# A graph network on one core: the add of a finished block's sums moves from VectorE to GpSimd, and the layer's factor into the second edge weight and bias

## The chip, the cores and the metric

One core of a Trainium2 chip. The metric is the time of one execution on the device in microseconds, as the median over runs. TensorE multiplies matrices, VectorE, ScalarE and GpSimd work on elements, SyncE starts the transfers. The engines run on their own and meet at semaphores.

## The reference

Rows of 3125 nodes with 64 values each go through three dense graph parts (not touched here) and then five layers that work on 53125 edges:

```python
h = jnp.maximum(_layernorm(x, axis=-1), 0.0)
x = x + _L3_gnn_ref(h, edge_index, edge_attr_32, ...)

# _L3_gnn_ref, with x = h and 5 layers
for l in range(W1.shape[0]):
    h = _leaky(x @ W1[l] + b1[l]) @ W2[l] + b2[l]
    e = _leaky(edge_attr @ We1[l] + be1[l]) @ We2[l] + be2[l]
    msg = h[src] * e * dot_scale[l]
    agg = jax.ops.segment_sum(msg, dst, num_segments=n)
    out = x + agg * res_w[l]
    mu = jnp.mean(out, axis=-1, keepdims=True)
    var = jnp.mean(jnp.square(out - mu), axis=-1, keepdims=True)
    x = (out - mu) * jax.lax.rsqrt(var + LN_EPS) * ln_g[l] + ln_b[l]
```

The factor of a layer is the product dot_scale[l] * res_w[l]. It can stand at the sums or at e, that is at We2 and be2.

## The kernel before

The nodes lie in 25 blocks of 128 (NB). The edges are sorted into 656 tiles of 128 edges each, by the block of their target and the block of their source; bucket_order() makes the list. All tiles with one target block that follow each other are a pass. A layer has four runs of passes: 8 near-near (9 tiles each), 17 far-near (8 tiles), 8 near-far (17 tiles), 17 far-far (18 tiles, the last a few less), so 50 passes a layer and 250 in all. A step works on 8 tiles (UNIT), so a layer has 82 steps and the stage 410.

One step s, with the line of each operation:

- TensorE: edge_rows (L1419, the second edge weight WE2), gather (L1440, 24 matmuls), on every second step hidden_edges for two steps (L1408), scatter_rows of step s-2 (L1460), which sums a pass in PSUM.
- VectorE: take_sums (L2113) if a pass ended three steps before, leaky_edges (L2086), e_sum (L2072, which adds the bias BE2), product (L2080), add_sums (L2129) if there was a take_sums, then the work on node groups. In layer 0 there is no e_sum but hot_targets (L2097) and hot_second_half (L2106).
- ScalarE: bias_edges (L944), mid_part of step s-1 (L955), high_part of step s (L950).
- GpSimd: rest (L771), low_part (L776), and for node groups weigh_rows and keep_rows (L792, L798). In layer 0 also cast_sources (L784, L787).

The values of a message are split into three bf16 parts: high_part, rest, mid_part, low_part, in this order between ScalarE and GpSimd. Each engine's order is a loop over s written out by hand; nothing is moved by a scheduler. product waits for rest of two steps before; scatter_rows waits for low_part.

take_sums adds the three parts of a pass's sums into block_sum, a tile with two buffers, and waits until the add_sums of two passes before is done (block_out). add_sums multiplies by RW (the layer's factor) and adds to the rows: X1 for the first pass of a block in a layer, H for the second. The places are set by these lines:

```python
taken_at[l * STEPS + t // UNIT + 3] = l * len(PASSES) + a
v.wait_ge(scatter_done, l * STEPS + PASSES[a][1] // UNIT + 1)
wait(v, block_out, at - 1)
```

In the near-near and far-near passes (steps 4 to 28 of a layer) there is a take at every step; after that at every second or third.

unit_weights() runs on VectorE before the stage. It clears the unused halves of the weights, splits the bias into parts (bias_parts), and then sets edge_weights_ready, for which TensorE waits before its first instruction of the stage. The product of res_w and dot_scale (L1758) comes behind that.

Of the kernel before, what the change touches and what calls it, by code (L numbers as in the profile page):

```python
# [6 lines left out]
NODES, D, EDGES, ED, LAYERS = 3125, 64, 53125, 32, 5  # L7
P = 128
NB = -(-NODES // P)
# [29 lines left out]
NODE_GROUPS = ((0, 8), (8, 14), (14, 20), (20, 25))  # L39
# [5 lines left out]
UNIT = 8  # L45
STEPS = SLOTTED // UNIT
# [30 lines left out]
def gnn_program(nc, x, src_t, dst_t, dst_r, attr_t, attr_rows, w_self1, w_neigh1, b_1, w_self2, w_neigh2, b_2,  # L77
# [6 lines left out]
    with ctx:  # L84
# [6 lines left out]
        def bc(ap, axis, n):  # L91

            a = ap.unsqueeze(axis)
            shape = list(a.shape)
            shape[axis] = n
            return a.to_broadcast(shape)
# [51 lines left out]
        H = carve([P, NB, D])  # L148
# [343 lines left out]
        def groups_at(step):  # L492

            return [(m, step - (m // 4 * STEPS + NODE_AT[m % 4])) for m in range(4 * LAYERS)]

        def loads_by(q):

            return 16 * len([k for k in range(PAIRED, q + 1) if k % RING == q % RING])
# [171 lines left out]
        def _(pool):  # L670
# [94 lines left out]
            def bucket_edges():  # L765

                def rest(u):
                    pool.wait_ge(high_done, u + 1)
                    wait(pool, mid_done, u - 1)
                    wait(pool, low_done, u - 1)  # L770
                    nc.gpsimd.tensor_tensor(rest_u[:, u % 2, :, :], msg_u[:, u % 2, :, :], parts_u[:, u % 3, :, 0, :],  # L771
                                            ALU.subtract).then_inc(rest_done, 1)

                def low_part(u):
                    pool.wait_ge(mid_done, u + 1)
                    nc.gpsimd.tensor_tensor(parts_u[:, u % 3, :, 2, :], rest_u[:, u % 2, :, :],  # L776
                                            parts_u[:, u % 3, :, 1, :], ALU.subtract).then_inc(low_done, 1)

                def cast_sources(q):
                    pool.wait_ge(slot_rows_in[q % HELD], 16 * (q // HELD + 1))  # L780
                    wait(pool, src_spread, 4 * (q - HELD + 1))
                    wait(pool, attr_turned, q - 1)
                    for r in range(2):
                        nc.gpsimd.tensor_copy(  # L784
                            packed[:, q % 2, :, 2 * ED * r:2 * ED * (r + 1)].rearrange("p j (h w) -> p j h w", h=2),
                            slot_rows[:, q % HELD, r * UNIT:(r + 1) * UNIT, 0:ED].rearrange("p (j h) w -> p j h w", h=2))
                    nc.gpsimd.tensor_copy(src_bf[:, q % HELD, :], slot_rows[:, q % HELD, :, ED]).then_inc(src_cast, 1)  # L787

                def weigh_rows(m):
                    k, b, n = group_of(m)  # L790
                    pool.wait_ge(rows_scaled, m + 1)
                    nc.gpsimd.tensor_tensor(X1[:, b, :], normed[:, b, :], bc(LG[:, k - 1, :], 1, n), ALU.mult)\  # L792
                      .then_inc(rows_weighed, 1)

                def keep_rows(m):
                    k, b, n = group_of(m)
                    pool.wait_ge(rows_weighed, m + 1)
                    nc.gpsimd.tensor_tensor(X1[:, b, :], X1[:, b, :], bc(LB[:, k - 1, :], 1, n), ALU.add)\  # L798
                      .then_inc(rows_kept, 1)

                def add_rows(m):
                    _, b, _ = group_of(m)
                    pool.wait_ge(rows_kept, m + 1)
                    nc.gpsimd.tensor_tensor(X[:, b, :], X[:, b, :], X1[:, b, :], ALU.add).then_inc(rows_added, 1)

                for s in range(-8, ALL_STEPS + 10):
                    if s % 2 == 0 and s // 2 + 4 < PAIRED:
                        cast_sources(s // 2 + 4)
                    if 0 <= s < ALL_STEPS:
                        rest(s)  # L810
                        low_part(s)
                    for m, t in groups_at(s):
                        if m == 4 * LAYERS - 1:
                            continue
                        if t == 7:
                            weigh_rows(m)
                        if t == 8:
                            keep_rows(m)
                        if t == 9 and m >= 4 * (LAYERS - 1):
                            add_rows(m)  # L820
# [748 lines left out]
        def _(v):  # L1569
            steps = [0]  # L1570

            def link(ins):

                steps[0] += 1
                ins.then_inc(dve, 1)
                v.wait_ge(dve, steps[0])
# [134 lines left out]
            def program(wide):  # L1711
# [36 lines left out]
                def unit_weights():  # L1748

                    for r in range(4):  # L1750
                        rows_of = slice(ED * r, ED * (r + 1))
                        link(V.memset(W1Z[rows_of, :, r // 2, 1 - r % 2, :], 0.0))
                        link(V.memset(W1Z[rows_of, :, 1 - r // 2, :, :], 0.0))
                    for r in range(2):
                        link(V.memset(WE2[D * r:D * (r + 1), :, 1 - r, :], 0.0))
                    bias_parts()
                    v.sem_inc(edge_weights_ready, 1)
                    link(V.tensor_tensor(RW[:, :], RW[:, :], DS[:, :], ALU.mult))  # L1758

                def edge_weights():  # L1760

# [304 lines left out]
                def edge_layers():  # L2066
# [47 lines left out]
                                        sums_ps[:, at % 2, :].rearrange("p (k d) -> p d k", k=3), AX.X, ALU.add)\  # L2114
                         .then_inc(block_taken, 1)

                    def add_sums(at):
                        l, a = divmod(at, len(PASSES))
                        c = PASSES[a][0]
                        v.wait_ge(block_taken, at + 1)  # L2120
                        if a < NB:
                            for g, (b0, b1) in enumerate(NODE_GROUPS):
                                if l > 0 and b0 == c:
                                    v.wait_ge(rows_kept, 4 * (l - 1) + g + 1)
                            before = X1
                        else:
                            v.wait_ge(block_out, at - NB + 1)
                            before = H
                        V.scalar_tensor_tensor(H[:, c, :], block_sum[:, at % 2, :], RW[:, l:l + 1], before[:, c, :],  # L2129
                                               ALU.mult, ALU.add).then_inc(block_out, 1)  # L2130

                    def total_rows(m):
                        k, b, _ = group_of(m)
                        done = max(a for a, (c, _) in enumerate(PASSES) if b.start <= c < b.stop)
# [56 lines left out]
                        v.wait_ge(rows_added, 3)  # L2191
                        V.tensor_tensor(X[:, b, :], X[:, b, :], X1[:, b, :], ALU.add).then_inc(rows_added, 1)

                    taken_at = {}
                    for l in range(LAYERS):
                        for a, (_, t) in enumerate(PASSES):
                            taken_at[l * STEPS + t // UNIT + 3] = l * len(PASSES) + a
                    for s in range(-2, ALL_STEPS + 12):
                        if s in taken_at:
                            take_sums(taken_at[s])  # L2200
                        if 0 <= s + 2 < ALL_STEPS:
                            leaky_edges(s + 2)
                        if STEPS <= s + 1 < ALL_STEPS:
                            e_sum(s + 1)
                        if 0 <= s + 1 < STEPS:
                            hot_targets(s + 1)
                        if 0 <= s < ALL_STEPS:
                            product(s)
                        if 0 <= s + 2 < STEPS:
                            hot_second_half(s + 2)  # L2210
                        if s in taken_at:
                            add_sums(taken_at[s])
                        for m, t in groups_at(s):
                            if t == 0:
                                total_rows(m)
                            if t == 1:
                                centre_rows(m)
                            if t == 3:
                                power_rows(m)
                            if t == 5:  # L2220
                                invert_rows(m)
                            if t == 6:
                                scale_rows(m)
                            if m >= 4 * (LAYERS - 1):
                                if t == 7 and m == 4 * LAYERS - 1:
                                    last_rows(m)
                                continue
                            if t in (12, 14):
                                leaky_group(m, (t - 12) // 2)
                            if t == 16:  # L2230
                                sum_group(m)
                            if t == 18:
                                rest_group(m)
                            if t == 20:
                                low_group(m)
# [166 lines left out]
```

## Time and profile before

| | |
|---|---|
| median of 3 runs | 2345.05 us |
| lowest and highest | 2337.07 and 2346.7 us |
| the profiled execution | 2338.44 us |
| its span | 2336.6 us |
| TensorE busy | 1971.2 us, 84% |
| VectorE busy | 1826.7 us, 78% |
| GpSimd busy | 1573.8 us, 67% |
| ScalarE busy | 1149.0 us, 49% |

The profile's page gives busy time per engine over the whole span. The stage of the edges runs from about 834 us to the end; its layers start (first L771 of each) near 834, 1238, 1511, 1783 and 2055 us. Busy time of VectorE and GpSimd holds time in which an instruction had started and stood still; so a duration far above the smallest of its kind is partly a wait. An idle time is given with what ended it.

### The profile page before, as it was taken

How to read it: one execution, taken by the hardware profiler on the slowest of the kernel's cores; microseconds unless marked ns; L12 is line 12 of the kernel's file. 1: busy time of each engine (PE TensorE's matmuls, PEld its weight loads, DVE VectorE, ACT ScalarE, POOL GpSimd, SP SyncE). 2: the span in 40 equal slices, each digit the busy share in tenths (PEclk: the TensorE clock that was granted, in tenths of full speed). 3: DMA queues.
4: the chain of work that ended last, by engine and by line, in shares of the span. 5: the costliest groups of instructions: out<-in, count | busy, mean ns of one | idle time of the engine just before them, and what ended most of it. 6: DMA issues, size and time to landing. Idle time of an engine off the chain costs nothing.

```text
span 2336.6 us, 62436 instructions
## 1 busy us (share of the span) xinstructions
PE 1971.2 (84%) x23587; PEld 1639.4 (70%) x23588; DVE 1826.7 (78%) x3056; ACT 1149.0 (49%) x1992; POOL 1573.8 (67%) x1444
## 2 busy tenths in 40 slices
PE   2466589659779388888879999999999999999996
PEld 0234489659769266766768888888887887888885
DVE  8888896682442679878878988898888978898886
ACT  3577401111110277777765555555555555555553
POOL 1577777227773057777656777777777777777776
PEclk9998799879889699999999999999999999999998
DMA  6121121002110123333324343333433333333332
GB/s 242 23 27 25 24 29 27 11 3 30 23 27 12 48 94 112 117 116 109 102 93 140 116 130 112 122 118 123 128 114 119 118 128 116 117 123 123 123 123 57
DMA packets 229870, 207.10 MB, mean 89 GB/s; under 512 B 135939, under 2 KB 144387, under 8 KB 228587
## 3 DMA queue, kind: packets, MB, share of 16 engines
q1 hardware_dynamic: 216299, 196.33, 28.3%
q0 software_dynamic: 13312, 7.27, 1.4%
q8 instruction: 169, 2.77, 0.5%
q14 instruction: 90, 0.74, 0.1%
HBM read 151.39 MB, written 52.13 MB: 87 GB/s over the span
## 4 chain that ended last, share of the span: by engine, by line
PE 35%; POOL 34%; DVE 14%; ACT 9%; issue 7%; DMA 1%; POOLq 1%; DVEq 0%; SPq 0%; ACTq 0%
POOL adj L771 15%; POOL adj L776 15%; PE agg_ps L1212 12%; ACT adj L955 7%; PE e_ps L1419 5%; PE agg_ps L1440 4%; PE agg_ps L1460 3%; PE z_ps L1408 3%; POOL adj L784 2%; PE agg_ps L1194 2%; DVE X L1815 2%; DVE outs L1893 1%; PE agg_ps L1185 1%; PE agg_ps L1187 1%; PE e_ps L1228 1%
## 5 line engine op out<-in xcount | busy, mean ns | idle before, releaser
L776 POOL TENSOR_TENSOR adj<-adj 128x512 bf16<-128x512 f32 x410 | 506.1, 1234 | 322.3 <-ACT adj L955 322.3
L742 POOL DMA_INDIRECT slots<-staged,slot_at x416 | 435.3, 1046 | 193.0 <-issue 130.2
L771 POOL TENSOR_TENSOR adj<-adj 128x512 f32<-128x512 f32 x410 | 529.8, 1292 | 8.5 <-ACT adj L950 8.1
L955 ACT ACTIVATE adj<-adj 128x512 bf16<-128x512 f32 x410 | 258.8, 631 | 517.5 <-POOL adj L771 515.6
L1419 PE MATMUL e_ps<-adj 128*128 128x128 f32 x3280 | 448.7, 280 | 6.3 <-DVE adj L2072 3.4
L1419 PEld LDWEIGHTS e_ps<-adj 128*128 128x128 f32 x3280 | 407.3, 193 | 36.1 <-issue 30.7
L2086 DVE SCALAR_TENSOR_TENSOR adj<-adj 128x512 f32<-128x512 f32 x410 | 394.2, 961 | 4.5 <-ACT adj L944 4.5
L1212 PE MATMUL agg_ps<-parts,adj 128*128 128x194 bf16 (+1 forms) x3750 | 336.9, 252 | 67.2 <-ACT parts L1122 67.2
L1212 PEld LDWEIGHTS agg_ps<-parts,adj 128*128 128x128 bf16 (+1 forms) x3750 | 329.9, 101 | 70.0 <-ACT parts L1122 68.1
L1460 PEld LDWEIGHTS agg_ps<-adj 128*128 128x128 fp8e4 x3280 | 260.1, 98 | 168.5 <-issue 157.6
L1440 PE MATMUL agg_ps<-adj 128*128 128x64 bf16 x9840 | 377.3, 193 | 0.0
L1440 PEld LDWEIGHTS agg_ps<-adj 128*128 128x128 fp8e4 x9840 | 363.0, 98 | 3.9
L1460 PE MATMUL agg_ps<-adj 128*128 128x192 bf16 x3280 | 348.3, 248 | 11.0 <-POOL adj L776 11.0
L2080 DVE TENSOR_TENSOR adj<-agg_ps,adj 128x512 f32<-128x512 f32 x410 | 281.1, 686 | 57.3 <-PE agg_ps L1440 46.7
L1408 PE MATMUL z_ps<-adj 64*128 64x512 f32 x820 | 277.0, 651 | 11.4 <-DMA adj<-turned_attr 10.0
L944 ACT ACTIVATE adj<-z_ps,adj 128x512 f32<-128x512 f32 x410 | 275.7, 672 | 7.4 <-PE z_ps L1408 7.4
L2072 DVE TENSOR_TENSOR adj<-e_ps,adj 128x512 f32<-128x512 f32 x328 | 224.7, 685 | 53.4 <-PE e_ps L1419 52.9
L950 ACT ACTIVATE adj<-adj 128x512 bf16<-128x512 f32 x410 | 252.7, 616 | 18.9 <-DVE adj L2080 18.8
L1109 ACT ACTIVATE turned_rows<-z_ps 128x512 f32<-128x512 f32 (+1 forms) x42 | 23.1, 550 | 322.7 <-PE z_ps L1220 322.7
L1913 DVE TENSOR_REDUCE cat<-agg_ps 128x256 f32<-128x768 f32 (+1 forms) x42 | 36.6, 872 | 184.4 <-PE agg_ps L1212 183.7
L2113 DVE TENSOR_REDUCE adj<-agg_ps 128x64 f32<-128x192 f32 x250 | 87.8, 351 | 115.3 <-PE agg_ps L1460 114.2
L1091 ACT ACTIVATE adj<-agg_ps 128x500 f32 x208 | 127.6, 613 | 50.8 <-PE agg_ps L1194 26.3
(291 smaller groups left out, 2259.6 us busy)
## 6 DMA issues: line engine op xcount, KB each, us to landing
adj<-turned_attr SPq DMA_DIRECT2D x164, 256.0 KB, 3.0
adj<-hot_sources SPq DMA_DIRECT2D x164, 256.0 KB, 3.7
adj<-hot_targets_in SPq DMA_DIRECT2D x164, 256.0 KB, 2.7
slots<-cat SPq DMA_DIRECT2D x8, 1394.0 KB, 18.0
adj<-slots SPq DMA_DIRECT2D x41, 272.0 KB, 3.5
turned_attr<-adj SPq DMA_DIRECT2D x41, 256.0 KB, 3.5
hot_sources<-adj SPq DMA_DIRECT2D x41, 256.0 KB, 2.0
hot_targets_in<-adj SPq DMA_DIRECT2D x41, 256.0 KB, 2.5
```

The costliest lines, as they stand in the source:

```text
L742: nc.gpsimd.indirect_dma_start(out=slots, out_offset=bass.IndirectOffsetOnAxis(ap=slot_at[:, t:t + 1], axis=0), in_=staged[:, k % 2, j, :] ...
L771: nc.gpsimd.tensor_tensor(rest_u[:, u % 2, :, :], msg_u[:, u % 2, :, :], parts_u[:, u % 3, :, 0, :], ALU.subtract).then_inc(rest_done, 1)
L776: nc.gpsimd.tensor_tensor(parts_u[:, u % 3, :, 2, :], rest_u[:, u % 2, :, :], parts_u[:, u % 3, :, 1, :], ALU.subtract).then_inc(low_done, 1)
L944: nc.scalar.activation(y_u[:, n % 2, :], z_ps[:, n % 2, :], ACT.Identity, bias=BE1[:, l:l + 1]).then_inc(y_done, 1)
L955: nc.scalar.activation(parts_u[:, n % 3, :, 1, :], rest_u[:, n % 2, :, :], ACT.Copy)\
L1212: last = nc.tensor.matmul(agg_ps[0:m, at:at + PW], adj[:, c, lo:lo + m], parts[:, c, :], start=c == 0, stop=c == NB - 1)
L1408: nc.tensor.matmul(z_ps[:, n % 2, :], W1Z[rows_of, l, u % 2, :, :], attr_u[rows_of, q % RING, :], start=True, stop=True).then_inc(z_done, 1)
L1419: last = nc.tensor.matmul(edge_ps[:, j * P:(j + 1) * P], act_u[:, n % 2, j * P:(j + 1) * P], WE2[:, l, :, :], start=l > 0, stop=True, skip ...
L1440: last = nc.tensor.matmul(g_ps[:, k, :], hot_src[:, q % RING * 2 + u % 2, k, :], Hp[:, b, r, :], start=r == 0, stop=r == 2)
L1460: last = nc.tensor.matmul(sums_ps[:, at % 2, :], hot_dst[:, q % RING * 2 + u % 2, k, :], parts_u[:, n % 3, k, :, :], start=first, stop=ends)
L2080: V.tensor_tensor(msg_u[:, n % 2, :, :], g_ps[:, :, :], e_u[:, n % 2, :, :], ALU.mult)\
L2086: V.scalar_tensor_tensor(act_u[:, n % 2, :], y_u[:, n % 2, :], 0.1, y_u[:, n % 2, :], ALU.mult, ALU.max).then_inc(act_done, 1)
```

## The change

add_sums is taken out of VectorE's order and put into GpSimd's, behind low_part of the same step, and is a plain add there. The factor of the layer is multiplied once into WE2 and BE2 in unit_weights, ahead of bias_parts and of the flag. take_sums stays on VectorE, with its wait for block_out.

```diff
@@ GpSimd, bucket_edges
+                def add_sums(at):
+                    l, a = divmod(at, len(PASSES))
+                    c = PASSES[a][0]
+                    pool.wait_ge(block_taken, at + 1)
+                    if a < NB:
+                        for g, (b0, _) in enumerate(NODE_GROUPS):
+                            if l > 0 and b0 == c:
+                                pool.wait_ge(rows_kept, 4 * (l - 1) + g + 1)
+                        before = X1
+                    else:
+                        pool.wait_ge(block_out, at - NB + 1)
+                        before = H
+                    nc.gpsimd.tensor_tensor(H[:, c, :], block_sum[:, at % 2, :], before[:, c, :], ALU.add)\
+                      .then_inc(block_out, 1)
...
                         rest(s)
                         low_part(s)
+                    if s in taken_at:
+                        add_sums(taken_at[s])
@@ VectorE, unit_weights
+                    link(V.tensor_tensor(RW[:, :], RW[:, :], DS[:, :], ALU.mult))
+                    for l in range(LAYERS):
+                        link(V.tensor_scalar(WE2[:, l, :, :], WE2[:, l, :, :], RW[:, l:l + 1], None, ALU.mult))
+                    link(V.tensor_tensor(BE2[:, :, :], BE2[:, :, :], bc(RW[:, :], 2, D), ALU.mult))
                     bias_parts()
                     v.sem_inc(edge_weights_ready, 1)
-                    link(V.tensor_tensor(RW[:, :], RW[:, :], DS[:, :], ALU.mult))
@@ VectorE, edge_layers
-                        V.scalar_tensor_tensor(H[:, c, :], block_sum[:, at % 2, :], RW[:, l:l + 1], before[:, c, :],
-                                               ALU.mult, ALU.add).then_inc(block_out, 1)
...
                         if 0 <= s + 2 < STEPS:
                             hot_second_half(s + 2)
-                        if s in taken_at:
-                            add_sums(taken_at[s])
```

GpSimd, in the far-near passes of layer 1, before (L771 is rest, L776 low_part, L792 and L798 belong to a node group):

```order
L792 TENSOR_TENSOR X<-adj 128x320
L771 TENSOR_TENSOR adj<-adj 128x512
L776 TENSOR_TENSOR adj<-adj 128x8x64
L798 TENSOR_TENSOR X<-X,adj 128x320
L771 TENSOR_TENSOR adj<-adj 128x512
L776 TENSOR_TENSOR adj<-adj 128x8x64
```

And after, where the same operations have the lines 776, 781, 812 and 818, and L796 is add_sums:

```order
L812 TENSOR_TENSOR X<-adj 128x320
L776 TENSOR_TENSOR adj<-adj 128x512
L781 TENSOR_TENSOR adj<-adj 128x8x64
L796 TENSOR_TENSOR adj<-adj,X 128x64
L818 TENSOR_TENSOR X<-X,adj 128x320
L776 TENSOR_TENSOR adj<-adj 128x512
```

An add stands behind each second subtraction, between two steps and ahead of the node group's operation.

VectorE, at one step of the same passes, before (L2113 is take_sums, L2086 leaky_edges, L2072 e_sum, L2080 product, L2129 add_sums, L2177 a node group's):

```order
L2113 TENSOR_REDUCE adj<-agg_ps 128x64
L2086 SCALAR_TENSOR_TENSOR adj<-adj 128x512
L2072 TENSOR_TENSOR adj<-e_ps,adj 128x512
L2080 TENSOR_TENSOR adj<-agg_ps,adj 128x512
L2129 SCALAR_TENSOR_TENSOR adj<-adj,X 128x64
L2177 TENSOR_TENSOR cat<-cat,adj 128x5x64
```

After, with the lines 2138, 2111, 2097, 2105 and 2187:

```order
L2138 TENSOR_REDUCE adj<-agg_ps 128x64
L2111 SCALAR_TENSOR_TENSOR adj<-adj 128x512
L2097 TENSOR_TENSOR adj<-e_ps,adj 128x512
L2105 TENSOR_TENSOR adj<-agg_ps,adj 128x512
L2187 TENSOR_TENSOR cat<-cat,adj 128x5x64
```

The add is gone from between the product and the next step, and nothing else has changed its place.

VectorE, at the end of unit_weights, after the change (L1778 to L1781 are the three new lines, L1761 to L1768 bias_parts):

```order
L1777 MEMSET adj 64x5x64 x2
L1778 TENSOR_TENSOR adj<-adj 128x5
L1780 TENSOR_SCALAR adj<-adj 128x128 x5
L1781 TENSOR_TENSOR adj<-adj 128x320
L1761 MEMSET adj 128x160
L1762 CAST adj<-adj 128x320
```

Seven instructions now stand between the last clearing and bias_parts; before, the 128x5 product was behind the flag and the other six didn't exist.

## Rows read from the trace of the kernel before

**Rows 1.** Engines by stretch: stretch, its us, busy us (instructions), clock, DMA share, GB/s

```profile
core 0: us, PE busy (x) PEld busy (x) DVE busy (x) ACT busy (x) POOL busy (x), PEclk, DMA share, GB/s
1255.50:1329.20 73.70, 73.18 (x953) 60.06 (x953) 70.10 (x124) 41.80 (x76) 58.13 (x46) 1.00 0.37 120
...
1238.20:1510.90 272.70, 270.27 (x3536) 222.69 (x3534) 237.40 (x388) 155.57 (x276) 210.46 (x172) 1.00 0.38 120
```

**Rows 2.** Waits of GpSimd in layers 1 to 4: us, times, longest

```profile
POOL adj L776 <- ACT adj L955: 242.4, 327, 0.7
POOL adj L771 <- ACT adj L950: 4.0, 6, 0.8
```

**Rows 3.** Chain of waits, a stretch on TensorE: start us, us, what

```profile
1404.52 0.68 PE agg_ps L1460 x8
...
1410.57 0.68 PE agg_ps L1460 x8
```

**Rows 4.** Timeline of VectorE, far-near passes of layer 1: start us, us, engine, line

```profile
1318.30 0.96 DVE L2129 SCALAR_TENSOR_TENSOR adj<-adj,X 128x64 f32<-128x64 f32 x1
...
1319.98 0.36 DVE L2113 TENSOR_REDUCE adj<-agg_ps 128x64 f32<-128x192 f32 x1 [0.33 <-PE agg_ps L1460]
1320.26 1.29 DVE L2086 SCALAR_TENSOR_TENSOR adj<-adj 128x512 f32<-128x512 f32 x1
...
1322.08 0.68 DVE L2080 TENSOR_TENSOR adj<-agg_ps,adj 128x512 f32<-128x512 f32 x1
```

**Rows 5.** Timeline of GpSimd and ScalarE (L950), the same stretch

```profile
1318.09 1.08 POOL L771 TENSOR_TENSOR adj<-adj 128x512 f32<-128x512 f32 x1
1319.91 1.09 POOL L776 TENSOR_TENSOR adj<-adj 128x512 bf16<-128x512 f32 x1 [0.74 <-ACT adj L955]
1320.96 1.54 POOL L771 TENSOR_TENSOR adj<-adj 128x512 f32<-128x512 f32 x1
...
1319.74 0.61 ACT L950 ACTIVATE adj<-adj 128x512 bf16<-128x512 f32 x1
```

**Rows 6.** Timelines of VectorE and GpSimd, last far-near take of layer 4

```profile
2145.68 0.34 DVE L2113 TENSOR_REDUCE adj<-agg_ps 128x64 f32<-128x192 f32 x1
...
2146.42 1.16 POOL L776 TENSOR_TENSOR adj<-adj 128x512 bf16<-128x512 f32 x1 [0.74 <-ACT adj L955]
```

**Rows 7.** Timelines of VectorE and GpSimd, near-far passes of layer 2

```profile
1613.54 0.27 DVE L2129 SCALAR_TENSOR_TENSOR adj<-adj 128x64 f32<-128x64 f32 x1
1613.73 0.68 DVE L2086 SCALAR_TENSOR_TENSOR adj<-adj 128x512 f32<-128x512 f32 x1
...
1610.78 1.09 POOL L776 TENSOR_TENSOR adj<-adj 128x512 bf16<-128x512 f32 x1 [0.74 <-ACT adj L955]
1611.83 1.54 POOL L771 TENSOR_TENSOR adj<-adj 128x512 f32<-128x512 f32 x1
1614.11 1.25 POOL L776 TENSOR_TENSOR adj<-adj 128x512 bf16<-128x512 f32 x1 [0.74 <-ACT adj L955]
...
1617.15 1.09 POOL L776 TENSOR_TENSOR adj<-adj 128x512 bf16<-128x512 f32 x1 [0.74 <-ACT adj L955]
```

**Rows 8.** Groups of GpSimd by form: count, busy us, mean ns, idle before

```profile
L798 POOL TENSOR_TENSOR X<-X,adj 128x320 f32<-128x320 f32 x4 | 3.0, 748 | 0.0
...
L738 POOL TENSOR_TENSOR adj<-adj,X 128x72 bf16<-128x72 bf16 x1 | 0.3, 323 | 0.0
```

**Rows 9.** Waits of TensorE from 780 to 850 us

```profile
PE agg_ps L1471 <- DVEq L1757: 12.9, 1, 12.9
```

**Rows 10.** Timeline of VectorE at the end of unit_weights

```profile
809.31 0.49 DVE L1743 TENSOR_TENSOR adj<-adj 128x320 f32<-128x320 f32 x1
...
811.11 0.17 DVE L1758 TENSOR_TENSOR adj<-adj 128x5 f32<-128x5 f32 x1
```

**Rows 11.** Line 2129 by stretch, layer 0: its us, busy us (instructions)

```profile
834.00:1238.00 404.00, 35.30 (x49) 0.98 0.35 111
```

**Rows 12.** Timelines of VectorE and GpSimd, far-near passes of layer 0

```profile
901.67 0.69 DVE L2129 SCALAR_TENSOR_TENSOR adj<-adj,X 128x64 f32<-128x64 f32 x1
902.29 0.34 DVE L2113 TENSOR_REDUCE adj<-agg_ps 128x64 f32<-128x192 f32 x1
...
906.98 1.14 DVE L2129 SCALAR_TENSOR_TENSOR adj<-adj,X 128x64 f32<-128x64 f32 x1
...
911.94 0.35 DVE L2113 TENSOR_REDUCE adj<-agg_ps 128x64 f32<-128x192 f32 x1
...
903.03 1.16 POOL L776 TENSOR_TENSOR adj<-adj 128x512 bf16<-128x512 f32 x1 [0.74 <-ACT adj L955]
```

More of the change, by code:

```diff
@@ L494, in groups_at @@
             return [(m, step - (m // 4 * STEPS + NODE_AT[m % 4])) for m in range(4 * LAYERS)]
+        taken_at = {}
+        for l in range(LAYERS):
+            for a, (_, t) in enumerate(PASSES):
+                taken_at[l * STEPS + t // UNIT + 3] = l * len(PASSES) + a
         def loads_by(q):
@@ L1755, in unit_weights @@
                         link(V.memset(WE2[D * r:D * (r + 1), :, 1 - r, :], 0.0))
+                    link(V.tensor_tensor(RW[:, :], RW[:, :], DS[:, :], ALU.mult))
+                    for l in range(LAYERS):
+                        link(V.tensor_scalar(WE2[:, l, :, :], WE2[:, l, :, :], RW[:, l:l + 1], None, ALU.mult))
+                    link(V.tensor_tensor(BE2[:, :, :], BE2[:, :, :], bc(RW[:, :], 2, D), ALU.mult))
                     bias_parts()
                     v.sem_inc(edge_weights_ready, 1)
-                    link(V.tensor_tensor(RW[:, :], RW[:, :], DS[:, :], ALU.mult))
                 def edge_weights():
@@ L2115, in take_sums @@
                          .then_inc(block_taken, 1)
[L2117 to L2128, printed above, removed]
-                        V.scalar_tensor_tensor(H[:, c, :], block_sum[:, at % 2, :], RW[:, l:l + 1], before[:, c, :],
-                                               ALU.mult, ALU.add).then_inc(block_out, 1)
                     def total_rows(m):
@@ L2192, in last_rows @@
                         V.tensor_tensor(X[:, b, :], X[:, b, :], X1[:, b, :], ALU.add).then_inc(rows_added, 1)
[L2194 to L2197, printed above, removed]
                     for s in range(-2, ALL_STEPS + 12):
```

## The prediction

> **What bounds the kernel now.** I read the waits of GpSimd first, then the engines by stretch, then the timelines of two stretches, and last the chain of waits. The change lives in the edge stage, 410 steps that take two thirds of the span. Each step is a ring: TensorE gathers, VectorE multiplies (L2080), ScalarE casts (L950), GpSimd subtracts (L771), ScalarE casts again (L955), GpSimd subtracts again (L776), TensorE scatters two steps later. In layers 1 to 4 GpSimd is idle at L776 327 times, 242.4 us in all, 0.74 us each, and at L771 6 times, 4.0 us in all [rows 2]. The first is no slack: it is the time ScalarE takes between the two subtractions of one step. So GpSimd starts the next step as soon as it ends the last. TensorE is as full: 270.27 of 272.70 us in layer 1, 73.18 of 73.70 in a part of it [rows 1]. On TensorE alone a pair of steps takes 6.05 us, from one scatter to the next but one [rows 3]; GpSimd alone would take 5.75 a pair: four subtractions of 1.09 [rows 5] less the 0.04 by which each start runs ahead of the end before, and two gaps of 0.74. The real pair is 6.4 to 6.7.
>
> The difference is on GpSimd. A subtraction takes 1.09 us, or 1.54 when VectorE's leaky step (L2086) was waiting at its start [rows 4, 5]. There the leaky step, 0.68 by itself, shows 1.29: it waited for the L776 that ran, got in ahead of L771 and held L771 up by 0.45. The small add that the change moves (L2129) doesn't do this: in the rows it stands at 0.96 us beside an L771 that takes its plain 1.08 [rows 4, 5]. It waits for GpSimd and ends in ScalarE's gap. The Trainium skill ("SBUF — State Buffer", section "Who interferes with whom") calls this an exclusive lock between a VectorE instruction with two SBUF inputs and a GpSimd one that reads SBUF, the later one blocked until the first ends. Taking 250 such instructions off VectorE speaks by that rule for a gain on GpSimd, which the rows above do not bear out; it is the third rival.
>
> **The change part by part.**
>
> *Set-up.* TensorE waits 12.9 us for the flag that follows the edge weights [rows 9], so what is put ahead of it counts in full: the 128x5 product 0.17, a 128x320 product 0.49 [rows 10], and five scalings of 128x128, which I put between those two, at 0.25; with 0.04 after each for the link it is 0.17 + 0.49 + 5 x 0.25 + 7 x 0.04 = **+2.2 us**, bounds 1.8 and 3.4 from 0.17 and 0.49 for the five. The 0.17 that leaves the place behind the flag gives nothing back, since VectorE then waits for the first edge rows.
>
> *A new instruction on GpSimd, 250 times.* The trace has no 128x64 add there. The nearest rows are 128x320 at 0.748 and 128x72 at 0.323 [rows 8]. The line through 0.748 and the 1.09 of 512 columns gives 0.29 at 64; the smaller row is bf16 and may hold a wait. I take 0.25, that is 0.21 from start to start, bounds 0.15 and 0.33. The Trainium skill ("GPSIMD Engine Reference", section "Engine selection") puts a two-input operation at about twice VectorE's time, which for L2129's 0.27 would be 0.54; by it the sum below would be some 60 us higher.
>
> *A new wait on VectorE.* The sums have two buffers, so take number n waits for add n-2. Before, that add was VectorE's own. Now it stands on GpSimd behind L776 of its step. In the near-near and far-near passes there is a take at every step, so VectorE at step s waits for GpSimd to have ended step s-2. Today it doesn't have to: the take starts at 1319.98, and the L776 of that step ends at 1319.91 + 1.09 = 1321.00 [rows 4, 5]. Of 23 such takes in each of layers 1 to 4 all 92 start 0.76 to 1.9 us before that end; in the last the take is at 2145.68 and L776 ends at 2147.58 [rows 6]. Behind the take VectorE has queued the leaky step, the sum and the product on which ScalarE, GpSimd and TensorE depend.
>
> I work the new ring out from the end of the add of step s-2 as zero. The take starts at 0.05; the leaky step asks at 0.32, but L771 of s-1 holds until 1.05; it passes and ends at 1.60 (0.55 after, as 1319.91 + 1.09 to 1320.26 + 1.29 shows); the product starts 0.53 later [rows 4] and ends at 2.80, ScalarE's cast (0.61) at 3.5. GpSimd meanwhile: gap to 1.79, L776 to 2.88, add to 3.05, and then waits for the cast until 3.58. The next take starts at 3.10, its leaky step takes 3.37 to 4.05, now with GpSimd idle, so L771 of s starts at 3.58 but runs only from 4.05 to 5.10; its ScalarE gap ends at 5.84, L776 at 6.93, the add at 7.1. The pair takes 7.1. Today it takes 73.7 us for 22 steps, 6.70 [rows 1]. TensorE's 6.05 fits in. So +0.4 for each of 46 pairs, **+18 us**; if VectorE's delay is hidden after all it is 0, if both steps of a pair lose what one does it is some 0.9, +41.
>
> *The node groups in the same stretch.* The 6.70 holds work of the former layer's node groups, two operations on GpSimd and a dozen on VectorE; the 7.1 doesn't. GpSimd's two count in full, 0.75 each [rows 8]. Most of VectorE's is hidden in the 1.9 us that it waits before the second take (5.25 to 7.15 in the ring above); I charge 1 us for the rest, 2.5 a layer: **+10 us**, bounds 0 and 20.
>
> *The other passes,* 27 in each of layers 1 to 4. Two takes are two or more steps apart there and the new wait has long been met. A pair takes 6.37: L776 at 1610.78 to L776 at 1617.15 [rows 7]. The next L771 is stretched to 1.54 and the L776 after it to 1.25. L2129 stands between product and leaky step (1613.54, 1613.73). Without it the leaky step starts 0.19 sooner and is over when L776 starts: 0.16 back; the add costs 0.21. Net +0.05 for each of 108, **+5 us**; bounds: the whole 0.21, +23, or every pair down to TensorE's 6.05, some -34.
>
> *Layer 0.* VectorE sheds 35.3 us of L2129 [rows 11], long because it waits for GpSimd. But its take at 902.29 would have to wait for L776, 903.03 + 1.16, and the add: +2.1. By the same hand method the pair stays at its 9.65 (902.29 to 911.94 [rows 12]): the 0.69 and 1.14 of L2129 go and the 2.1 comes, and half of the last is met by waits for GpSimd that fall away. The 25 other passes may give 0.1 each: **-3 us**, bounds -20 and +12.
>
> Sum: 2 + 18 + 10 + 5 - 3 = **+32 us** on the profiled execution's 2338.4, which gives 2371. That execution is at the low end of the runs shown (2337 to 2347, median 2345), so I add half the gap of 6.6: **2374 us**. About 0.5% (12 us) is what a measurement of this kernel can tell from no change, 2333 to 2357.
>
> **The rivals.**
>
> *No change, 0.20.* The adds fall into time in which GpSimd would have waited for TensorE, which is 99% busy; the set-up and a few us remain: 2338 + 2 + 3 is 2343, up to 2350. For it: TensorE's busy share. Against: GpSimd's 6 short waits at L771.
>
> *Slower by more, 0.17.* The add is 0.33 or more and the leaky step gets ahead of it as it gets ahead of L771 now, so each pass costs 0.33 to 0.45 in layers 1 to 4 and the group work lies open: 200 x 0.12 more than above and +10, 2405.
>
> *Faster, 0.13.* This is the other side. With L2129 gone the leaky step starts while ScalarE holds the gap, and no longer meets L771. It decides if the stretch of 0.45 vanishes in more than half the pairs: then 27 x 4 / 2 pairs or so and more fall toward 6.05, -30 with layer 0 at -15, against +10 of the rest: 2310. Against it: in the rows the stretched L771 follows a leaky step that comes from a take that waited for TensorE, not for L2129 (1611.83 [rows 7]).
>
> *That the change doesn't do what it says, under 0.01:* the order lists show the add behind L776 in each step with a take.
>
> **How the numbers follow.** The forecast has 0.50: bounds of its terms reach from about 2350 to 2400. The range takes in no change and most of the worse case and leaves out the gain: 2336 to 2410. Faster by over 0.5%: 0.12. Within: 0.18 (no change, and the low edge of the forecast). Slower: 0.70.
>
> **What would show it.** In the profile of the changed kernel: GpSimd waits at the first subtraction for ScalarE's first cast many times in layers 1 to 4, in the first 28 steps, not 6 times; VectorE's take waits for GpSimd's add; that stretch takes some 78 us for 22 steps, not 73.7; the new add shows about 0.25 us; layers 1 to 4 take 279 to 281 us, not 272; the near-far pair 6.4. I am wrong if the take waits for the add and the stretch isn't longer, if the add takes 0.5, or if layer 0 moves by over 15 us.

## The result and the profile after

The changed kernel takes 2394.99 us (median of 4 runs, 2392.28 to 2396.24), the kernel before 2342.49 on the same chips: a ratio of 1.0224, 95% interval 1.0202 to 1.0245. It is slower by some 52 us; 32 were forecast. The profiled execution took 2394.32 us with a span of 2392.6, 56 more than the span before.

In the changed kernel the lines have moved: on GpSimd the first subtraction is L776 and the second L781 (771 and 776 before), the add L796, the cast of sources L804 and L807 (784, 787). On VectorE the take is L2138 (2113), the leaky step L2111 (2086), the product L2105 (2080), hot_targets L2122 (2097). On ScalarE the cast behind the product is L972 (950), the one between the subtractions L977 (955).

The page's first part, busy us (share) xinstructions:

```profile
span 2392.6 us, 62441 instructions
...
PE 1985.6 (83%) x23587; PEld 1646.7 (69%) x23588; DVE 1724.4 (72%) x2812; ACT 1150.7 (48%) x1992; POOL 1603.8 (67%) x1694
```

VectorE lost 102 us of busy time and GpSimd gained only 30, and still the kernel is longer. The engines by stretch answer to [rows 1]: the same 22 steps of layer 1, and layer 1:

```profile
1273.60:1354.60 81.00, 73.13 (x967) 60.39 (x966) 61.03 (x102) 44.06 (x78) 60.40 (x69) 1.00 0.33 109
1251.60:1535.10 283.50, 273.16 (x3537) 223.86 (x3535) 218.02 (x338) 156.45 (x276) 217.76 (x222) 1.00 0.35 116
```

In the first row TensorE does the same 73.1 us of work in 81.0 us instead of 73.7. The clock granted to it is 1.00, the upper level of 2.4 GHz, before and after. The waits in layers 1 to 4 (us, times, longest) tell who holds it up:

```profile
POOL adj L781 <- ACT adj L977: 242.4, 327, 0.8
POOL adj L776 <- ACT adj L972: 17.1, 43, 0.7
...
DVE adj L2138 <- PE agg_ps L1482: 92.1, 62, 2.9
DVE adj L2138 <- POOL adj L796: 85.7, 89, 1.9
```

The first row is that of [rows 2], unchanged: GpSimd waits there for ScalarE's cast between its two subtractions. GpSimd's wait at the first subtraction has gone from 4.0 us in 6 times to 17.1 in 43. The last row is new: the take waits for GpSimd's add 89 times. One pair of steps in that stretch, VectorE and then GpSimd (start us, us):

```profile
1329.02 0.36 DVE L2138 TENSOR_REDUCE adj<-agg_ps 128x64 f32<-128x192 f32 x1 [0.44 <-POOL adj L796]
1329.30 0.68 DVE L2111 SCALAR_TENSOR_TENSOR adj<-adj 128x512 f32<-128x512 f32 x1
...
1333.11 0.36 DVE L2138 TENSOR_REDUCE adj<-agg_ps 128x64 f32<-128x192 f32 x1 [1.53 <-POOL adj L796]
1333.38 1.22 DVE L2111 SCALAR_TENSOR_TENSOR adj<-adj 128x512 f32<-128x512 f32 x1
...
1327.57 1.09 POOL L781 TENSOR_TENSOR adj<-adj 128x512 bf16<-128x512 f32 x1 [0.74 <-ACT adj L977]
1328.62 0.30 POOL L796 TENSOR_TENSOR adj<-adj,X 128x64 f32<-128x64 f32 x1
1329.32 1.60 POOL L776 TENSOR_TENSOR adj<-adj 128x512 f32<-128x512 f32 x1 [0.40 <-ACT adj L972]
1331.67 1.09 POOL L781 TENSOR_TENSOR adj<-adj 128x512 bf16<-128x512 f32 x1 [0.74 <-ACT adj L977]
1332.72 0.29 POOL L796 TENSOR_TENSOR adj<-adj,X 128x64 f32<-128x64 f32 x1
1332.97 1.08 POOL L776 TENSOR_TENSOR adj<-adj 128x512 f32<-128x512 f32 x1
1334.79 1.09 POOL L781 TENSOR_TENSOR adj<-adj 128x512 bf16<-128x512 f32 x1 [0.74 <-ACT adj L977]
```

It is the ring of the prediction: one take waits 1.53 us and its leaky step then stands behind L776; the other waits 0.44, its leaky step stretches L776 to 1.60, which itself came 0.40 late. L781 to the next L781 but one is 1334.79 - 1327.57 = 7.22 us for a pair of steps, where the ring worked out gave 7.1.

The set-up, and what an add takes (min/median/max in ns):

```profile
PE agg_ps L1493 <- DVEq L1783: 15.2, 1, 15.2
...
L796 POOL TENSOR_TENSOR adj<-adj,X x125: 290/297/615, 858.1 to 2204.8; 128x64 f32<-128x64 f32 x125
```

TensorE's wait for the flag is 15.2 where it was 12.9 [rows 9]. An add is 0.297 us, and the next instruction starts 0.25 to 0.26 after it.

Where the 56 us of the span come from, by the starts of the first subtractions: 2.4 before the first; 11.0 in layer 0, of which 9.4 lie in steps 6 to 28; 43.3 in layers 1 to 4, of which 27.5 lie in steps 6 to 28; 0.6 less at the end. Of the 11.0 only the 9.4 are firm: what is left of layer 0 takes anything from 296 to 302 us in the kernels below that keep four places for slots and the cast where it was. The piece that the prediction has wrong is layer 0. There VectorE, SyncE and GpSimd show (rows of three timelines):

```profile
907.48 0.74 DVE L2131 TENSOR_SCALAR adj<-agg_ps,lane 128x512 fp8e4<-128x512 f32 x1
911.33 0.36 DVE L2138 TENSOR_REDUCE adj<-agg_ps 128x64 f32<-128x192 f32 x1 [3.11 <-POOL adj L796]
911.61 1.22 DVE L2111 SCALAR_TENSOR_TENSOR adj<-adj 128x512 f32<-128x512 f32 x1
912.74 1.22 DVE L2122 TENSOR_TENSOR adj<-iota_lo,adj 128x1024 fp8e4<-128x1024 f32 x1
...
904.01 0.38 SPq L614 DMA_DIRECT2D adj<-slots  x1
...
914.41 0.38 SPq L614 DMA_DIRECT2D adj<-slots  x1
...
907.20 0.74 POOL L804 COPY adj<-adj 128x256 f32<-128x256 f32 x2 [2.44 <-DMA adj<-slots]
...
908.05 1.09 POOL L776 TENSOR_TENSOR adj<-adj 128x512 f32<-128x512 f32 x1
909.89 1.09 POOL L781 TENSOR_TENSOR adj<-adj 128x512 bf16<-128x512 f32 x1 [0.74 <-ACT adj L977]
910.93 0.30 POOL L796 TENSOR_TENSOR adj<-adj,X 128x64 f32<-128x64 f32 x1
```

The take waits 3.11 us, not the 2.1 that I had put down. Read as a ring it closes, and I call it ring R. The slots are rows of edge data that a transfer brings into one of four places (HELD); a place comes free when GpSimd's cast and VectorE's hot_targets have read it. The load of slots is issued at 904.01 (SPq L614 is SyncE), GpSimd waits for it at its cast until 907.20, then come both subtractions and the add to 911.23, the take, the leaky step and hot_targets to 913.96, and hot_targets frees the place for the next load, which is issued at 914.41. That is 10.40 us for a pair, where the pair took 9.65 [rows 12]. SyncE's own waits from 850 to 960 us name hot_targets; the transfer that waits there (L646) is the one just ahead of the load in SyncE's order:

```profile
SPq L646 <- DVE adj L2122: 27.7, 10, 2.8
```

### The profile page after: what moved, and what is told of

It reads as the page before. It is cut to its first block, busy times and chain, and to the rows that moved or that the text cites. A ratio compares the mean times of both kernels' runs of the same rounds, so it can differ in the third digit from the quotient of the medians.

```text
span 2392.6 us, 62441 instructions
## 1 busy us (share of the span) xinstructions
PE 1985.6 (83%) x23587; PEld 1646.7 (69%) x23588; DVE 1724.4 (72%) x2812; ACT 1150.7 (48%) x1992; POOL 1603.8 (67%) x1694
## 4 chain that ended last, share of the span: by engine, by line
POOL 37%; PE 21%; issue 17%; DVE 15%; ACT 8%; DMA 1%; POOLq 1%; DVEq 0%; SPq 0%; ACTq 0%
POOL adj L776 18%; PE agg_ps L1234 13%; POOL adj L781 12%; ACT adj L977 6%; POOL adj L796 3%; POOL adj L804 2%; PE agg_ps L1216 2%; DVE X L1840 2%; PE agg_ps L1207 1%; DVE adj L2097 1%; DVE outs L1918 1%; ACT adj L972 1%; DVE adj L2105 1%; PE agg_ps L1209 1%; PE e_ps L1250 1%
## 5 line engine op out<-in xcount | busy, mean ns | idle before, releaser
L781 POOL TENSOR_TENSOR adj<-adj 128x512 bf16<-128x512 f32 x410 | 487.0, 1188 | 328.5 <-ACT adj L977 328.5
L776 POOL TENSOR_TENSOR adj<-adj 128x512 f32<-128x512 f32 x410 | 494.2, 1205 | 21.2 <-ACT adj L972 20.2
L977 ACT ACTIVATE adj<-adj 128x512 bf16<-128x512 f32 x410 | 258.3, 630 | 518.9 <-POOL adj L776 518.6
L2111 DVE SCALAR_TENSOR_TENSOR adj<-adj 128x512 f32<-128x512 f32 x410 | 389.9, 951 | 5.1 <-ACT adj L966 4.7
L2105 DVE TENSOR_TENSOR adj<-agg_ps,adj 128x512 f32<-128x512 f32 x410 | 280.8, 685 | 54.2 <-PE agg_ps L1462 44.0
L972 ACT ACTIVATE adj<-adj 128x512 bf16<-128x512 f32 x410 | 252.9, 617 | 80.6 <-DVE adj L2105 80.5
L1430 PE MATMUL z_ps<-adj 64*128 64x512 f32 x820 | 282.4, 650 | 10.8 <-DMA adj<-turned_attr 9.9
L2138 DVE TENSOR_REDUCE adj<-agg_ps 128x64 f32<-128x192 f32 x250 | 89.0, 356 | 249.0 <-POOL adj L796 124.4
```

Of the source, the lines that this page charges most:

```text
L972: nc.scalar.activation(parts_u[:, n % 3, :, 0, :], msg_u[:, n % 2, :, :], ACT.Copy)\
L977: nc.scalar.activation(parts_u[:, n % 3, :, 1, :], rest_u[:, n % 2, :, :], ACT.Copy)\
L1430: nc.tensor.matmul(z_ps[:, n % 2, :], W1Z[rows_of, l, u % 2, :, :], attr_u[rows_of, q % RING, :], start=True, stop=True).then_inc(z_done, 1)
L2105: V.tensor_tensor(msg_u[:, n % 2, :, :], g_ps[:, :, :], e_u[:, n % 2, :, :], ALU.mult)\
L2111: V.scalar_tensor_tensor(act_u[:, n % 2, :], y_u[:, n % 2, :], 0.1, y_u[:, n % 2, :], ALU.mult, ALU.max).then_inc(act_done, 1)
```

## The experiments

Each ratio is to the kernel before, from runs on the same chip, with its 95% interval; a difference in us between two rows is the difference of their ratios times 2341, or of their medians where both ran on one chip. "Stretch" is the time from the first subtraction of step 6 of a layer to that of step 28 (the passes with a take at every step), "rest" what is left of the layer of 82 steps. All in us, read from each kernel's trace.

| kernel | ratio | layer 0: stretch, whole | layer 2: stretch, rest |
|---|---|---|---|
| before | 1 | 106.3, 404.3 | 74.1, 198.0 |
| changed | 1.0224 (1.0202 to 1.0245) | 115.7, 415.3 | 81.0, 201.2 |
| factor alone | 0.9983 (0.9971 to 0.9995) | 106.0, 408.2 | 74.0, 197.6 |
| changed, four buffers | 1.0085 (1.0066 to 1.0103) | 104.4, 401.5 | 75.6, 201.8 |
| before, with the wait | 1.0079 (1.0062 to 1.0097) | 113.5, 412.3 | 76.4, 198.5 |
| before, no add | 0.9940 (0.9922 to 0.9957) | 103.9, 403.8 | 73.3, 196.3 |
| add in the gap | 0.9989 (0.9980 to 0.9999) | 106.3, 405.1 | 75.0, 196.3 |
| add in the gap, four buffers | 0.9944 (0.9930 to 0.9958) | 104.2, 404.9 | 73.3, 196.3 |
| four buffers, add twice | 1.0341 (1.0323 to 1.0358) | 109.0, 405.2 | 81.9, 208.7 |
| gap, four buffers, add twice | 0.9962 (0.9947 to 0.9977) | 104.0, 399.6 | 73.5, 197.4 |
| before, four buffers | 0.9995 (0.9981 to 1.0010) | 106.3, 403.8 | 74.1, 198.0 |
| changed, cast last | 1.0657 (1.0639 to 1.0675) | 130.4, 519.8 | 81.0, 201.3 |
| gap, four, cast last | 1.0467 (1.0450 to 1.0485) | 141.3, 526.6 | 73.3, 196.3 |
| changed, five places for slots | 1.0127 (1.0110 to 1.0144) | 103.8, 396.9 | 81.0, 201.3 |

My theory was W: most of the loss is the wait of VectorE's take for GpSimd's add. The rival P: it is the price of 250 adds on a GpSimd that has no time. A third, R, is for layer 0 alone: the ring through the load of slots.

**The factor alone.** The second half of the change on the kernel before:

```diff
-                        V.scalar_tensor_tensor(H[:, c, :], block_sum[:, at % 2, :], RW[:, l:l + 1], before[:, c, :],
-                                               ALU.mult, ALU.add).then_inc(block_out, 1)
+                        V.tensor_tensor(H[:, c, :], block_sum[:, at % 2, :], before[:, c, :], ALU.add)\
+                         .then_inc(block_out, 1)
```

> The second half of the change alone: the factor goes into WE2 and BE2, the add stays on VectorE and is a plain add. Both theories: only the set-up grows, TensorE's wait for the weights' flag is 2.2 to 2.4 us longer and the time is 2 to 3 us above before. If it moves by more than 5 us, the plain add meets GpSimd differently from the scaled one, and the set-up isn't all.

TensorE's wait is 15.2 us, as in the changed kernel, so the set-up costs the 2.3. But the time is 0.17% below before, not 2 to 3 us above: layers 1 to 3 take 0.5 to 0.8 us less each. VectorE's plain add is shorter than the one with the factor, 0.215 us against 0.277 by the median; that this is where the time comes back isn't shown. So beyond the 2.3 of set-up this half is no part of the loss. (Layer 0 is 3.9 us longer in this profile, and not in its stretch; there a few us between two kernels mean nothing, as said above.)

**Four buffers.**

```diff
-        block_sum = carve([P, 2, D])
+        block_sum = carve([P, 4, D])
-                        wait(v, block_out, at - 1)
+                        wait(v, block_out, at - 3)
```

and `at % 4` in take and add.

> The changed kernel with four buffers for the block sums, so that take n waits for add n-4, which is long done. Theory W (the wait of VectorE's take for GpSimd's add is most of the loss): the near-near and far-near stretch of layers 1 to 4 falls from 81 us for 22 steps to 75 or 76, that of layer 0 from 115.7 to about 107, and the whole by 30 to 38 us, to some 15 to 25 us above before. Theory P (the price of the add on a full GpSimd, with its meetings with the leaky step, is most of it): the time falls by less than 12 us.

W's numbers came out: 1.0224 becomes 1.0085, some 33 us, with layer 2's stretch at 75.6 and layer 0's at 104.4, and the take no longer waits for the add at all. The rest of a layer stays at 201.8: that is P's part.

**The wait without the work.**

```diff
                         wait(v, block_out, at - 1)
+                        wait(v, low_done, step_of[at - 2] + 1 if at > 1 else 0)
```

step_of is the step in whose order the add of a pass stood.

> The kernel before, whose take also waits until GpSimd has ended the second subtraction of the step in which the add of two passes before stood; the add stays on VectorE. It is the new wait without the new work. Theory W: slower than before by 25 to 40 us, with the far-near stretches at 79 to 82 us for 22 steps in layers 1 to 4 and 112 to 117 in layer 0. Theory P: slower by under 12 us.

0.79%, some 19 us: between the 25 or more of W and the under 12 of P, so it bears out neither. In layer 0 the stretch is 113.5, 7.2 above before, where the changed kernel has 9.4. In layers 1 to 4 it is 76.4, only 2.3 more than before, where the changed kernel has 6.9 more. The waits of VectorE in layers 1 to 4:

```profile
DVE adj L2119 <- POOL adj L776: 47.4, 40, 1.5
```

against 85.7 us in 89 times with the add on GpSimd. So wait and add are not a sum: alone they cost 2.3 and 1.5 (four buffers against before) in a layer's stretch, together 6.9; in the whole time 19 and 20 alone (the 20 has the set-up and what VectorE saves in it), 52 together. "Most of the loss is the wait" holds in the sense that taking the wait away gives back 33 of the 52, and not in the sense that the wait alone costs them. The add of 0.26 stands in the ring that the wait closes, and with it nearly every take of these passes waits (89 of 100), not two in five.

**No add.** The add is left out, so the sums never reach the rows, and the flag is raised at once:

```diff
-                        V.scalar_tensor_tensor(H[:, c, :], block_sum[:, at % 2, :], RW[:, l:l + 1], before[:, c, :],
-                                               ALU.mult, ALU.add).then_inc(block_out, 1)
+                        v.sem_inc(block_out, 1)
```

> The kernel before without the add of the sums: it is left out, and the rows of each layer are not added to. It shows what taking the add off VectorE could give at most. Theory W and P: layers 1 to 4 are bound by GpSimd and TensorE, so 0 to 10 us there; layer 0 gives up to 10 us: 2325 to 2342 in all. If VectorE's part is worth more than 20 us, the gain that the change gave away is larger than I think.

0.6%, some 14 us, is all that leaving the add out of VectorE's order gives, 2.5 us in layer 2, of which 1.7 lie outside the stretch. The 90.9 us that VectorE shows for it in layers 1 to 4 bought little: most of that time another engine would have held the work up anyway.

**The add in the gap.** GpSimd waits 0.74 us between its two subtractions. The add goes there:

```diff
                         rest(s)
-                        low_part(s)
                     if s in taken_at:
                         add_sums(taken_at[s])
+                    if 0 <= s < ALL_STEPS:
+                        low_part(s)
```

> The changed kernel with the add between GpSimd's two subtractions of a step, where GpSimd waits 0.74 us for ScalarE, and still two buffers. If the price of the add is only that it stands in GpSimd's full row, it goes to nothing here, and since the add is ready 1.1 to 1.2 us sooner in its step the take's wait shrinks to 0 to 0.8: 2335 to 2355. If GpSimd's and VectorE's meeting at the same memory is what costs, the leaky step takes the gap first, the add comes after it and still pushes the second subtraction: 2365 or more.

With two buffers the loss is gone. The rest of layer 2 is 196.3, as without any add; the stretch is 75.0, and the take still waits, by far less (all layers):

```profile
DVE adj L2139 <- POOL adj L796: 26.3, 34, 1.5
```

> The same with four buffers, so without the wait: the best this division of work can do. If both costs are gone the time is that of the kernel before, plus 2.3 of set-up, less some of the 13 us that leaving out VectorE's add gave: 2328 to 2342. If the price of the add stays at its 6 us a layer: 2355 to 2360, as with four buffers and the add at the end of the step.

With four buffers it is the fastest kernel that still does the whole work, 0.9944, 2328 us, and layers 1 to 4 take to 0.1 us what the kernel without the add takes. The rows of GpSimd in layer 2 show why it is free:

```profile
1600.16 1.09 POOL L776 TENSOR_TENSOR adj<-adj 128x512 f32<-128x512 f32 x1
1601.20 0.74 POOL L796 TENSOR_TENSOR adj<-adj,X 128x64 f32<-128x64 f32 x1
1601.99 1.09 POOL L781 TENSOR_TENSOR adj<-adj 128x512 bf16<-128x512 f32 x1
1603.03 1.09 POOL L776 TENSOR_TENSOR adj<-adj 128x512 f32<-128x512 f32 x1
1604.08 0.30 POOL L796 TENSOR_TENSOR adj<-adj,X 128x64 f32<-128x64 f32 x1
1604.86 1.09 POOL L781 TENSOR_TENSOR adj<-adj 128x512 bf16<-128x512 f32 x1 [0.49 <-ACT adj L978]
```

The add shows 0.74 here, as VectorE's leaky step ran at its start (1600.47 to 1601.80). Even so L781 starts at 1601.99, and that is 0.74 after the end of L776 at 1601.25, the same gap as without an add [rows 5].

**The add twice,** the first time into a spare tile (an instruction of the same form more at each pass), at the end of the step and in the gap:

```diff
+                    nc.gpsimd.tensor_tensor(dummy[:, at % 4, :], block_sum[:, at % 4, :], before[:, c, :], ALU.add)\
+                      .then_inc(dummy_done, 1)
                     nc.gpsimd.tensor_tensor(H[:, c, :], block_sum[:, at % 4, :], before[:, c, :], ALU.add)\
```

> The changed kernel with four buffers and each add on GpSimd done twice, the first into a spare tile: the price of 250 more adds by themselves, with no wait changed. If an add costs its place in GpSimd's row (0.30 us less the overlap of 0.04) in layers 1 to 4, 200 x 0.26 is 52 us at most; if it costs what the first did beside the plain kernel with the add on VectorE (6 us a layer), 25 us: 2380 to 2412. Under 10 us would mean that the first add's price is not its time on GpSimd but that it moved VectorE's order.

> The same doubling with the add in the gap. Two adds of 0.30 fit in 0.74 if nothing else wants the memory: under 8 us more than with one in the gap. If the gap is mostly taken by the leaky step, 20 us or more above it.

At the end of the step 250 more adds cost 59 us, 2418.2 in all and above the 2412 that I had as the most; in layers 1 to 4 that is 13 to 14 a layer, 0.27 each, the whole of their time. The first 250 were cheaper: four buffers against no add is 2359.2 - 2326.7 = 32 us with 2.3 of set-up in it, about 0.12 each. In the gap 250 more cost 3 to 4 us (layers 1 to 4 lose 6, and layer 0 happens to be 5 shorter). So P's mechanism is real and is one of place.

**Four buffers on the kernel before.**

> A control: the kernel before with four buffers for the block sums and nothing else. There the add that the take waits for is VectorE's own and already done, so both theories say no change, 2335 to 2345. A gain of over 8 us would mean that the buffers, not the place of the add, made the best kernel fast.

No change: it is not the buffers as such.

**Layer 0: the cast last.** To cut ring R I moved GpSimd's cast of sources from the head of its step to behind the add:

```diff
-                    if s % 2 == 0 and s // 2 + 4 < PAIRED:
-                        cast_sources(s // 2 + 4)
...
                     if s in taken_at:
                         add_sums(taken_at[s])
+                    if s % 2 == 0 and s // 2 + 4 < PAIRED:
+                        cast_sources(s // 2 + 4)
```

> The changed kernel, two buffers and add last, but in layer 0 GpSimd's cast of the next sources (L804, L807) stands behind the add of its step, not ahead of the first subtraction. Theory R (layer 0 lost its 11 us by a ring: hot_targets, the load of slots, the cast, both subtractions, the add, the take, hot_targets again, 10.4 us a pair): the ring is cut, so layer 0's near-near and far-near stretch falls from 115.7 to 108 or less and the time by 7 to 12 us, to 2383 to 2388. The rival, that layer 0 lost only by the direct wait of the take for the add: it stays at 113 or more. Layers 1 to 4 keep their 81 us for 22 steps by both.

> The best kernel so far (add in the gap, four buffers) with the cast of the next sources behind the step's other work. There is no ring to cut there by the first theory, as the take waits for no add: within 5 us of 2328. If the transfer of slots holds up layer 0 by itself (GpSimd waits for it 43 us in layer 0 of the kernel before), 5 to 15 us less.

Both missed by over 100 us, all of it in layer 0. In the program's order TensorE turns the cast rows (L1493) at the head of its own step two later, ahead of the gather on which the product, and so both subtractions, depend. Its waits for the cast from 850 to 960 us, and from 1000 to 1300, where most of the loss lies (in the changed kernel 2.9 us in 3 times, and 0.6 in one from 1000 to 1250):

```profile
PE agg_ps L1493 <- POOL adj L807: 24.5, 9, 3.4
```

```profile
PE agg_ps L1493 <- POOL adj L807: 80.1, 23, 4.5
```

I had put the cast into a longer ring than the one I cut. These two runs say nothing for or against ring R.

**Layer 0: five places for slots.** The same cut with all orders kept, by one constant, the number of places for the rows of slots:

```diff
-HELD = 4
+HELD = 5
```

> The changed kernel with five places for the rows of slots instead of four, all orders kept: each load of slots starts one pair of steps sooner, and GpSimd's cast finds it landed. Theory R (the ring of 10.4 us a pair in layer 0 through hot_targets, the load of slots and the cast): layer 0's stretch falls from 115.7 for 22 steps to 105 to 110, GpSimd's wait at the cast for the load goes, and the time falls by 6 to 12 us, to about 2383 to 2389. The rival, that only the direct wait of the take for the add counts there: 114 to 117 and no change. Layers 1 to 4 as in the changed kernel by both.

The stretch falls to 103.8, below that of the kernel before, and the time by 23 to 25 us, where at most 12 were expected. Of the profiled execution's 25, 11.9 lie in layer 0's stretch, 6.5 in the rest of that layer, and 6.5 before its first subtraction, which comes at 829.8 instead of 836.3. Only the 11.9 can be put down to the fifth place: what is left of layer 0, 293.1, is only 2.5 below the least of the kernels with four places, and the first subtraction comes anywhere from 829.7 to 839.0 in the kernels with four places. The waits of GpSimd from 850 to 960 us, changed kernel and this one:

```profile
POOL adj L804 <- DMA adj<-slots: 28.1, 11, 3.1
POOL adj L781 <- ACT adj L977: 21.3, 21, 1.3
```

```profile
POOL adj L781 <- ACT adj L977: 24.6, 24, 1.3
```

The wait for the load is gone. The stretch also falls below the 106.3 of before, where GpSimd waited for the load as well. So the load probably held it up before the change too, and the change made that ring longer; five places on the kernel before weren't tried. The take still waits for the add here, 22.7 us in that window, and it costs nothing that the stretch shows. Ring R needs both links: with four buffers the take's wait goes and the stretch is 104.4, with five places the load's wait goes and it is 103.8.

## Why the prediction was right and where it was wrong

*The direction and the mechanism.* Slower, by a new wait of the take for GpSimd's add in the near-near and far-near passes. That was right in layers 1 to 4: four buffers, which take that wait away and leave all else, give back 33 of 52 us.

*The set-up,* +2.2: TensorE waits 2.3 longer.

*The ring in layers 1 to 4,* 7.1 a pair and +18, with +10 for the node groups: 27.5 for both terms together. That 28 meets it is in part luck. In each layer nine of the stretch's 11 pairs have no work of a node group on GpSimd; they take 7.24 on average. The two that have it take 15.80 together, in layer 1:

```profile
1288.27 1.09 POOL L776 TENSOR_TENSOR adj<-adj 128x512 f32<-128x512 f32 x1
...
1295.50 0.75 POOL L812 TENSOR_TENSOR X<-adj 128x320 f32<-128x320 f32 x1
...
1299.79 0.75 POOL L818 TENSOR_TENSOR X<-X,adj 128x320 f32<-128x320 f32 x1
...
1304.07 1.09 POOL L776 TENSOR_TENSOR adj<-adj 128x512 f32<-128x512 f32 x1
```

Against 74.1 / 11 = 6.74 before, the ring costs 0.50 for each of 44 pairs, 22 us and not 18, and the groups 15.80 - 2 x 7.24 = 1.3 a layer, 5 us and not 10. One was too small and the other too large.

*The signs.* The take's wait and the wait at the first subtraction came as said (89 and 43 times). The stretch was to take some 78 us and took 81.0: the 78 is 11 pairs of 7.1 and leaves out the 2.5 of the node groups that the sum had. Layers 1 to 3 took 282.2 to 283.5, not 279 to 281, by the other passes.

*The new add on GpSimd,* 0.25 taken: 0.297. The line through the rows of 320 and 512 columns gave 0.29 and was right; the prediction went below it without a reason.

*The other passes,* +5 for 108 of them: 15.8 for all that is outside the stretches in layers 1 to 4. The term was mis-sized. I followed one near-far pair, at +0.05; one after the change takes 6.46 against 6.37, here from first subtraction to first subtraction (L776 after the change) in layer 2, and the mean over the 108 is 0.15.

```profile
1650.26 1.09 POOL L776 TENSOR_TENSOR adj<-adj 128x512 f32<-128x512 f32 x1
...
1656.01 0.74 POOL L796 TENSOR_TENSOR adj<-adj 128x64 f32<-128x64 f32 x1
1656.72 1.09 POOL L776 TENSOR_TENSOR adj<-adj 128x512 f32<-128x512 f32 x1
```

The leaky step that used to stretch the subtraction by 0.45 now stretches the add in front of it, to 0.74, and the add's own 0.3 comes on top. The saving that I counted against it, 0.16 a pass, is there in part only: without any add the rest of layer 2 is 1.7 us shorter, 0.06 for each of its 27 passes.

*Layer 0,* -3: +11.0. This is the step that failed. The prediction kept the pair at its 9.65 by the hand method, with half of the take's new wait met by waits for GpSimd that fall away. It went to 10.40 in the rows above, and to 115.7 / 11 = 10.5 on average: the hand method had the engines in it and not the queue. GpSimd's cast waits for a load of slots, SyncE issues that load only when VectorE's hot_targets is done, and the take, which stands ahead of hot_targets, now waits for the add. In [rows 12] only GpSimd's subtraction is shown; the wait at L784 for the transfer was in the view of waits of layer 0 of the kernel before, and I left it out of the ring:

```profile
POOL adj L784 <- DMA adj<-slots: 43.2, 34, 2.9
```

With a fifth place for slots the loss in layer 0's stretch goes.

*The rivals.* No change had TensorE's 99% for it; the share was real, and still 7 us a stretch came on top of the same work. The faster rival had the leaky step that no longer meets the subtraction: without the add at all the kernel gains 0.6%, so that rival couldn't have reached its 2310. The slower one asked for 0.33 to 0.45 a pass; an add at the end of a step costs 0.27 when its like is added a second time. Its time of 2405 lies nearer to the measured 2395 than the forecast does, but what it leaves out, layer 0, is where the largest miss was.

The sum of the terms was 24 us short of the 56 by which the profiled span grew: 14 in layer 0, 11 in the other passes, less 1 for the rest. The forecast of 2374 was 21 short of the median, which lies within the range of 2336 to 2410.

## What to carry to other kernels

Work that goes to another engine goes into a place in that engine's order: in a gap where it waits for someone else 250 adds were as good as free, behind the last operation of the step the first 250 cost about half their time and the next 250 all of it. A hand-over that used to be inside one engine becomes a wait between two, so ask how many buffers lie between producer and consumer and how far ahead the waiting engine ran (here 0.8 to 1.9 us), and what stands behind the wait. And follow a ring through the transfer queues too: a load that is issued when a place comes free is a link like any instruction.

## What the runs showed of the hardware

A GpSimd add of 128x64 f32 takes 0.297 us, 0.26 from start to start, where VectorE's add of the same form took 0.215 (the factor alone; with the factor in it the instruction took 0.27 at its least [rows 7]); at 128x512 it is 1.09 against 0.68. The Trainium skill ("GPSIMD Engine Reference", section "Engine selection") has two-input operations at about twice VectorE's time; the ratio here is 1.6 for 512 columns and 1.4 for 64.

```profile
L2132 DVE TENSOR_TENSOR adj<-adj,X x125: 207/216/1145, 849.3 to 2149.9; 128x64 f32<-128x64 f32 x125
```

Busy time overstates what an instruction is worth where it stands still beside the other engine's: VectorE showed 126 us for its 250 adds (35.3 and 90.9, where 250 of 0.27 would be 68), and leaving them out gave 14.
